# Layer 0 of a four-layer GNN: a third of the running sums on TensorE, and a new order of work for three engines

**Trace summary.** The page is one execution under the profiler, slowest core; times in us unless marked ns, Lnnn a source line. Parts: engine busy times, 40 slices in busy tenths (PEclk is TensorE's granted clock), DMA queues, the critical chain, the costliest instruction groups (busy, mean ns, idle before and its releaser), DMA issues. The chain is left out here.

```text
span 10960.2 us, 166040 instructions
## 1 busy us (share of the span) xinstructions
PE 9234.3 (84%) x41310; PEld 6666.5 (61%) x41310; DVE 9260.5 (84%) x14774; ACT 8253.0 (75%) x16314; POOL 6871.2 (63%) x6233
## 2 busy tenths in 40 slices
PE   5888888888888339997998588888799979988997
PEld 2333333333333137776887477777688858877886
DVE  8999999999999889895555599999588858876886
ACT  4888888888888328885886488888488848876885
POOL 3444444446566437776776677777277757766776
PEclk8888888888878669998999799999799979998998
DMA  3555555555545449996997111111399969987996
GB/s 120 187 187 184 184 186 186 184 186 190 188 178 185 176 134 311 310 311 198 287 287 217 48 46 46 46 46 43 111 338 336 337 191 335 338 287 242 337 338 192
DMA packets 756893, 2256.63 MB, mean 206 GB/s; under 512 B 278665, under 2 KB 426782, under 8 KB 679934
## 3 DMA queue, kind: packets, MB, share of 16 engines
q10 hardware_dynamic: 161280, 1027.68, 25.9%
q1 hardware_dynamic: 395150, 984.91, 25.8%
q0 software_dynamic: 200304, 242.20, 9.9%
HBM read 1321.84 MB, written 932.33 MB: 206 GB/s over the span
## 5 line engine op out<-in xcount | busy, mean ns | idle before, releaser
L617 POOL DMA_INDIRECT h<-in_x,idx x1568 | 1659.7, 1059 | 1742.2 <-DVE PX L759 940.0
L707 ACT ACTIVATE PX<-PX,h 128x16 f32<-128x16 f32 x12544 | 2528.7, 295 | 6.4
L2089 PE MATMUL PS<-mhr,lhs 128*128 128x392 f32 x6272 | 1249.7, 356 | 194.2 <-DVE lhs L2253 194.1
L2056 POOL DMA_INDIRECT myg<-node_table,mix x784 | 1133.6, 1446 | 399.4 <-issue 234.1
L654 PE MATMUL PS<-M,minus_ident 128*128 128x512 f32 x1568 | 1125.6, 838 | 279.6 <-DVE M L743 279.1
L2152 ACT ACTIVATE mhr<-mhb 128x1568 fp32r<-128x1568 bf16 x784 | 1142.0, 1505 | 276.9 <-DVE mhb L2243 237.8
L2089 PEld LDWEIGHTS PS<-mhr,lhs 128*128 128x128 f32 x6272 | 1143.2, 192 | 276.6 <-ACT mhr L2152 217.1
L1568 PEld LDWEIGHTS PS<-every_weight,dstf 128*128 128x128 f32 x8960 | 1214.4, 190 | 116.3 <-DVE dstf L1701 18.4
L1568 PE MATMUL PS<-every_weight,dstf 128*128 128x144 f32 (+1 forms) x8960 | 1243.4, 282 | 6.8 <-DVE dstf L1701 6.3
L642 PE MATMUL PS<-waug,efT 17*128 17x256 f32 x6272 | 985.2, 443 | 147.9 <-DVE e L719 116.6
L642 PEld LDWEIGHTS PS<-waug,efT 17*128 17x128 f32 x6272 | 655.5, 206 | 735.0 <-issue 378.0
(11 more groups left out here) (433 smaller groups left out, 20598.5 us busy)
## 6 DMA issues: line engine op xcount, KB each, us to landing
softmax_maxima<-M SPq DMA_DIRECT2D x196, 1024.0 KB, 4.0
softmax_denominators<-ST SPq DMA_DIRECT2D x196, 1024.0 KB
softmax_numerators<-ST SPq DMA_DIRECT2D x196, 1024.0 KB
one_hot_rows_of_sources<-r0hb ACTq DMA_DIRECT2D x224, 896.0 KB
r1hb<-one_hot_rows_of_sources ACTq DMA_DIRECT2D x224, 896.0 KB
c0hb<-one_hot_rows_of_sources ACTq DMA_DIRECT2D x224, 896.0 KB
c1hb<-one_hot_rows_of_sources ACTq DMA_DIRECT2D x224, 896.0 KB
c2hb<-one_hot_rows_of_sources ACTq DMA_DIRECT2D x224, 896.0 KB
```

The source lines that it names most:

```text
L617: PO.indirect_dma_start(h[b.k][:, q, :], None, io["x"], bass.IndirectOffsetOnAxis(ap=idx[b.k][:, q:q + 1], axis=0))\
L707: act = S.activation(PX[b.k][:, 1, t, D * i:D * i + D], PX[b.k][:, 0, t, D * i:D * i + D], ACT.Copy, scale=h[b.k][:, t, i:i + 1])
L2056: PO.indirect_dma_start(yg[b.k][:, q, :], None, table8, bass.IndirectOffsetOnAxis(ap=ix[b.k][:, q:q + 1], axis=0)).then_inc(m_g[b.k], 16)
L2089: mm = PE.matmul(PS[:, 6 + k, 0:A7 // 2], lhs[(G * b.k + q) % 2][:, 2 * two + r, part, :], hr[(2 * G * b.k + j) % 4][:, r, k * A7 // 2:(k ...
```

**Old kernel.**

| | before |
|---|---|
| median of three runs | 10955.71 us (10955.38 to 10956.51) |
| the profiled execution, its own time | 10961.44 us |
| span of the profile | 10960.2 us |
| busy over the span | VectorE (DVE) 84%, TensorE (PE) 84%, ScalarE (ACT) 75%, GpSimd (POOL) 63% |
| 500 to 600 us, in layer 0 | DVE 99.34 us, PE 82.64 us, ACT 83.02 us, POOL 48.49 us; clock 0.83 |
| 3500 to 3550 us, in layer 0 | DVE 49.37 us, PE 43.64 us, ACT 41.38 us; clock 0.80 |
| 3650 to 3700 us, the end of layer 0's blocks | DVE 38.06 us, PE 16.15 us, ACT 20.17 us |

**Task.**

```python
def _L0_gnn_ref(feat, efeat, W_msg, b_msg, W_attn, b_attn, src, dst):
    w_m = (efeat @ W_msg + b_msg).reshape(E, in_f, -1)      # E x 16 x 16
    w_a = (efeat @ W_attn + b_attn).reshape(E, in_f, -1)
    h_src = feat[src][:, :, None]
    e1 = w_m * h_src
    e2 = w_a * h_src
    seg_max = jax.ops.segment_max(e2, dst, num_segments=N)
    ex = jnp.exp(e2 - seg_max[dst])
    denom = jax.ops.segment_sum(ex, dst, num_segments=N)
    attn = ex / denom[dst]
    ft = jax.ops.segment_sum(e1 * attn, dst, num_segments=N)
    return ft.sum(axis=1)
```

**Modification.** The running sums of a block's first five tiles stay on VectorE. For tiles 5, 6 and 7 TensorE makes them: the identity times the tile's products, plus a diagonal matrix of the edge flags (`keep_diag`) times the sums of the tile ahead, both into one PSUM bank, and ScalarE copies the bank to `ST` (`take_sums`). ScalarE also makes the three diagonals of each block. VectorE multiplies five tiles by the source rows in place of four, and ScalarE three in place of four. The logits less maxima take two PSUM banks in place of four, and two banks hold the new sums. There are two buffers of `ST` in place of four, and two of `e2` in place of one. All three engines take their pieces of blocks b to b-3 in a new order.

```diff
         h = [sb(f"h{k}", [CH, TB0, D], F32, L) for k in range(U0)]
         efT = [sb(f"efT{k}", [128, 2, CH], F32, L) for k in range(U0)]
...
-        ST = [sb(f"ST{k}", [CH, 2, TB0, C2], F32, L) for k in range(U0)]
...
-        e2 = sb("e2", [CH, TB0, C2], F32, L)
+        e2 = [sb(f"e2{k}", [CH, TB0, C2], F32, L) for k in TWO]
...
-        below = PS[0:CH, 4:8, :].rearrange("p b (t c) -> p (b t) c", c=C2)
+        below = PS[0:CH, 4:6, :].rearrange("p b (t c) -> p (b t) c", c=C2)
+        FIRST = 5
+        ON_PE = TB0 - FIRST
+        chained = [[sb(f"keep_diag{k}{q}", [CH, CH], F32, L) for q in range(ON_PE)] for k in TWO]
...
-        OWN = 4
+        OWN = 5
+        l_dg, l_ps, l_sp = sem("l_dg"), sem("l_ps"), sem("l_sp")
...
+        def sum_ps(q):
+            return PS[0:CH, 6 + (q - FIRST) % 2, :]
+
+        def summed(b):
+
+            return (l_sp, b.count(ON_PE, ON_PE)) if ON_PE else (l_s, b.count(TB0, TB0))
...
                 SP.nop(nofuse=True)
                 for c in TWO:
-                    SP.dma_start(s_rows_c[c][:, b.cols(), :], ST[b.k][:, c, :, :]).then_inc(l_st[b.k], 16)
+                    SP.dma_start(s_rows_c[c][:, b.cols(), :], ST[b.k % 2][:, c, :, :]).then_inc(l_st[b.k], 16)
 
...
             def put_back(b, n):
                 PE.wait_ge(l_e2, b.count(2, 1 + n // 2))
-                if due(m := b.on(-1).count(3, 2 - n // 2)):
-                    PE.wait_ge(l_ex, m)
-                PE.matmul(PS[0:CH, 4 + n, :], ident[:, :], e2[:, 2 * n:2 * n + 2, :], start=True, stop=False)
+                if n > 1:
+                    if due(m := b.on(-1).count(3, 2)):
+                        PE.wait_ge(l_ex, m)
+                else:
+                    PE.wait_ge(l_ex, b.count(3, 1))
+                PE.matmul(PS[0:CH, 4 + n % 2, :], ident[:, :], e2[b.k % 2][:, 2 * n:2 * n + 2, :], start=True, stop=False)
 
...
+            def add_products(b, q):
+                PE.wait_ge(l_p, b.count(2, 2))
+                if due(n := b.count(ON_PE, q - FIRST - 1)):
+                    PE.wait_ge(l_sp, n)
+                PE.matmul(sum_ps(q), ident[:, :], PX[b.k][:, :, q, :], start=True, stop=False)
+
+            def add_sums(b, q):
+                PE.wait_ge(l_dg, b.count(1, 1))
+                if q == FIRST:
+                    PE.wait_ge(l_s, b.count(FIRST, FIRST))
+                else:
+                    PE.wait_ge(l_sp, b.count(ON_PE, q - FIRST))
+                PE.matmul(sum_ps(q), chained[b.k % 2][q - FIRST][:, :], ST[b.k % 2][:, :, q - 1, :],
+                          start=False, stop=True).then_inc(l_ps, 1)
+
+            def steps(b, b1, b2, b3):
+                if b:
+                    weigh_logits(b, 0)
+                if b3:
+                    add_sums(b3, 5)
+                if b1:
+                    put_back(b1, 2)
+                    less_maxima(b1, 2)
+                if b:
+                    weigh_logits(b, 1)
+                if b3:
+                    add_sums(b3, 6)
+                if b2:
+                    weigh_messages(b2, 1)
+                if b3:
+                    add_products(b3, 7)
+                if b1:
+                    put_back(b1, 1)
+                if b3:
+                    add_sums(b3, 7)
+                if b1:
+                    less_maxima(b1, 1)
+                    put_back(b1, 0)
+                    less_maxima(b1, 0)
+                if b2:
+                    add_products(b2, 6)
+                    add_products(b2, 5)
+                if b1:
+                    weigh_messages(b1, 0)
+                if b:
+                    put_back(b, 3)
+                    less_maxima(b, 3)
...
             def body(b):
...
+                steps(b, b.before(1), b.before(2), b.before(3))
 
             def last(b):
-                for n in (3, 2, 1, 0):
-                    less_maxima(b, n)
+                steps(None, b, b.before(1), b.before(2))
+                steps(None, None, b, b.before(1))
+                steps(None, None, None, b)
+                PE.wait_ge(*summed(b))
                 search_tensor()
...
-            loop(PE, body, NB0, TB0, first=first, last=last, u=U0)
+
+            loop(PE, body, NB0, TB0, last=last, u=U0)
...
+            def diagonals(b):
+
+                if not ON_PE:
+                    return
+                S.wait_ge(l_fl[b.k], b.slot(16, 16))
+                for q in range(FIRST, TB0):
+                    act = S.activation(chained[b.k % 2][q - FIRST][:, :], ident[0:CH, 0:CH], ACT.Copy, scale=flb[b.k][:, q, 1:2])
+                act.then_inc(l_dg, 1)
+
...
-                S.activation(PX[b.k][:, 0, 4 * half:4 * half + 4, :], below[:, 4 * half:4 * half + 4, :], ACT.Exp).then_inc(l_ex, 1)
+                if due(summed(b.on(-U0))[1]):
+                    S.wait_ge(*summed(b.on(-U0)))
+                S.activation(PX[b.k][:, 0, 4 * half:4 * half + 4, :], below[:, :, :], ACT.Exp).then_inc(l_ex, 1)
+
...
+            def by_source(b, t):
+
+                S.wait_ge(l_ex, b.count(3, 1 if t > 3 else 2))
+                for i in range(D):
+                    act = S.activation(PX[b.k][:, 1, t, D * i:D * i + D], PX[b.k][:, 0, t, D * i:D * i + D], ACT.Copy,
+                                       scale=h[b.k][:, t, i:i + 1])
+                if t == 6:
+                    act.then_inc(l_x, 1)
+
+            def take_sums(b, q):
+                S.wait_ge(l_ps, b.count(ON_PE, q - FIRST + 1))
+                if due(n := (b2 := b.on(-2)).slot(32, 32)):
+                    S.wait_ge(l_st[b2.k], n)
+                S.activation(ST[b.k % 2][:, :, q, :], sum_ps(q).rearrange("p (a c) -> p a c", a=2), ACT.Copy).then_inc(l_sp, 1)
+
+            def steps(b, b1, b2):
+                if b1:
+                    by_source(b1, 6)
+                if b:
+                    exp_half(b, 1)
+                if b2:
+                    take_sums(b2, 6)
+                if b:
+                    by_source(b, 7)
+                if b2:
+                    take_sums(b2, 7)
+                if b:
+                    diagonals(b)
+                    exp_half(b, 0)
+                    by_source(b, 5)
+                    exp_factor(b)
+                if b1:
+                    take_sums(b1, 5)
...
                 if q == 0:
                     V.wait_ge(l_fl[b.k], b.slot(16, 16))
                     V.wait_ge(l_e2, b.count(2, 1))
+                    if due(n := b.on(-2).count(2, 2)):
+                        V.wait_ge(l_le, n)
                     if due(n := (b2 := b.on(-2)).slot(16, 16)):
                         V.wait_ge(l_ms[b2.k], n)
                 if q == 4:
                     V.wait_ge(l_e2, b.count(2, 2))
+                if q == TB0 - 1 and due(n := b.count(1, 0)):
+                    V.wait_ge(l_a, n)
                 if due(n := b.count(TB0, q)):
                     V.wait_ge(l_fw, n)
                 prev = m[:, q - 1, :] if q else M[1 - b.k % 2][:, TB0 - 1, :]
                 V.scalar_tensor_tensor(out=m[:, q, :], in0=prev, scalar=flb[b.k][:, q, 0:1],
-                                       in1=e2[:, q, :], op0=ALU.add, op1=ALU.max).then_inc(l_fw, 1)
+                                       in1=e2[b.k % 2][:, q, :], op0=ALU.add, op1=ALU.max).then_inc(l_fw, 1)
 
             def backward(b, n):
                 q, m = TB0 - 2 - n, M[b.k % 2]
@@ -753,20 +848,20 @@
 
             def exp_by_source(b):
                 P = PX[b.k]
-                V.wait_ge(l_ex, b.count(3, 3))
-                if due(n := b.on(-U0).count(TB0, TB0)):
-                    V.wait_ge(l_s, n)
+                V.wait_ge(l_ex, b.count(3, 2))
+                if due(summed(b.on(-U0))[1]):
+                    V.wait_ge(*summed(b.on(-U0)))
                 V.tensor_tensor(P[:, 1, 0:OWN, :].rearrange("p t (i o) -> p t i o", i=D),
                                 P[:, 0, 0:OWN, :].rearrange("p t (i o) -> p t i o", i=D),
                                 bc(h[b.k][:, 0:OWN, :], D, 3), ALU.mult).then_inc(l_t, 1)
 
             def carried(b):
-                if due(n := b.slot(32, 0)):
-                    V.wait_ge(l_st[b.k], n)
+                if due(n := (b2 := b.on(-2)).slot(32, 32)):
+                    V.wait_ge(l_st[b2.k], n)
                 V.wait_ge(l_ex, b.count(3, 3))
-                if due(n := b.count(TB0, 0)):
-                    V.wait_ge(l_s, n)
-                V.tensor_tensor(ST[b.k][:, :, 0, :], ST[(b.k - 1) % U0][:, :, TB0 - 1, :],
+                if due(summed(b.on(-1))[1]):
+                    V.wait_ge(*summed(b.on(-1)))
+                V.tensor_tensor(ST[b.k % 2][:, :, 0, :], ST[1 - b.k % 2][:, :, TB0 - 1, :],
                                 bc(cf[b.k % 2][:, :], 2, 1), ALU.mult).then_inc(l_q, 1)
...
-                    V.wait_ge(l_s, b.count(TB0, q))
+                    V.wait_ge(l_s, b.count(FIRST, q))
...
+            def steps(b, b1, b2, b3):
+                if b1:
+                    backward(b1, 2)
+                if b3:
+                    sum_step(b3, 4)
```

(135 more changed lines are left out.)

**Estimate beforehand.** VectorE was taken to bound layer 0, TensorE second; blocks of about 16.9 us save 1.1 to 1.2 us 196 times, about 230 us, less some 15 us for filling and draining: 10735 us, range 10620 to 10890 us.

**Outcome.** The kernel now needs 1.7% less time.

| | before | after |
|---|---|---|
| median, four runs each | 10955.54 us (10954.38 to 10956.51) | 10772.76 us (10769.5 to 10777.9) |
| ratio | | 0.9833 (95% interval 0.9822 to 0.9845) |
| the profiled execution, and the span | 10961.44 and 10960.2 us | 10777.9 and 10776.6 us |
| one block of layer 0, mean of 195 | 18.16 us | 17.16 us (170 of them 17.1 us) |
| 1000 to 3000 us: DVE, PE, clock | 1988.34 us, 1677.38 us, 0.81 | 1926.26 us, 1994.38 us, 1.00 |

The kernel became 183 us faster. The first stands at 133.29 us before and at 141.45 us after, the last at 3673.72 and at 3487.82 us: 195 times 0.995 us are 194 us, and the pipeline starts 8 us later.

The account below looks back on a forecast made before the run.

Parts of the forecast that it names:

- VectorE bounds; it loses 1.9 us or a bit less, and alone would allow 16.2 us a block: Layer 0, VectorE: 18.0 us a block, less 2.2 us for three sum steps, plus 0.3 us for a fifth tile.
- ScalarE stays near 15 us: ScalarE, per block: loses sixteen small operations, about 3.2 us, and gains three diagonals and three copies, about as much.
- TensorE at full clock needs about 16.3 us, level with VectorE: TensorE, per block: 11 us before; six more 128x512 matmuls at about 0.9 us each make it the second bound.
- A fuller TensorE keeps most of the high clock; some low-clock time is left: TensorE's clock: mean 0.85 before, but 1.00 in a stretch where it was 99% busy, so mostly high afterwards.
- The allowance of some 0.6 us for low clock and in-order waits: Per block: two engines at 16.2 to 16.3 us, with in-order waits and some low-clock time, give about 16.9 us.
- The strongest way to the other side: TensorE's waits keep its clock near 0.80; its 20.4 us bounds the block, kernel about 11400 us; slower given 0.10.
- 1.1 to 1.2 us off each of 196 blocks: Layer 0: blocks fall to about 16.9 us, a gain of about 230 us over 196 blocks.
- 15 us for filling and draining: Whole pipeline: some 15 us of the gain lost to longer filling and draining.

**Why the prediction was right in direction and range, and short of the block's true price.**

The kernel went from 10955.5 to 10772.8 us. 10735 us was forecast, in 10620 to 10890 us.

**The main cause.** Three sum steps of 0.744 us per block left VectorE, which had been busy 1988 of 2000 us and had set an 18.16 us block; a fifth tile of the multiplication by source rows came back for 0.26 us. The block now takes 17.16 us, and TensorE sets it: it is busy 1994 of 2000 us at a granted clock of 1.00, and its own start-to-start times add to 17.1 us. With the sums put back on VectorE, in the new order and with the fifth tile, the kernel took 10988.7 us and 18.27 us a block, so there is no gain without the moved sums.

**"VectorE bounds; it loses 1.9 us or a bit less, and alone would allow 16.2 us a block."** Right in kind, a little off in size. Where TensorE was lightened by half of the products' work, 167 of 195 blocks took 16.6 or 16.7 us. VectorE thus lost about 1.6 us. A sum step was taken at its length of 0.743 us, but the next operation starts 0.66 us after it, so three are 2.0 us and, less 0.3 us for the fifth tile, about 1.7 us. The base was also short: the whole stage has a mean block of 18.16 us, not the 18.0 us read from counting one operation in 2000 us.

**"ScalarE stays near 15 us."** Near enough: it was busy 1661 of 2000 us before and 1653 after, 15.1 and 14.2 us a block, and it did not bound.

**"TensorE at full clock needs about 16.3 us, level with VectorE."** This is the step that failed. The counts were right, 14 matmuls of 0.86 us and four groups of 17-row matmuls. Missing were the passages between the two kinds, about 0.1 us each, eight in a block: 0.8 us. With the message group moved next to a logits group TensorE's block fell from 17.08 to 16.78 us, and the kernel took 10731.8 us with the same matmuls. Of TensorE being 100% busy the Trainium skill, "Trainium Kernel Development and Optimization", section "Performance Expectations", says that matmul busy time is a bad measure of how near a kernel is to its limit; that reordered kernel agrees, as it took out 0.3 us a block that had counted as busy.

**"A fuller TensorE keeps most of the high clock; some low-clock time is left."** Right, and too cautious: the clock was 1.00 and not 0.81 in layer 0. The allowance of some 0.6 us for low clock and in-order waits stood in for the passages that were not counted, so the forecast of 16.9 us came near 17.16 us for a partly wrong reason.

**The strongest way to the other side**, a clock near 0.80, 20.4 us a block and 11400 us, did not come: TensorE was busy 1994 of 2000 us, so there was hardly any idle time behind which the clock could fall. It was a real danger: with two tiles on TensorE in place of three, 35 blocks took 20.6 or 20.7 us, each at a clock of 0.75 where the short blocks have 1.00, and the kernel took 10894.5 us. With the products' three matmuls left out, 47 blocks took 18.2 or 18.3 us at a clock of 0.91, and the kernel 10764.6 us; with half of that work put back only 3 blocks took 18.4 us, and the kernel took 10695.2 us, at a clock of 1.00. So the low clock, and not the waits that both kernels share, held back the kernel with the products left out. The Trainium skill, "TensorE: Matmul & The Clock Gate", section "Part 1: The HAM clock gate", has activity as what releases the full clock; these runs agree.

**The sum.** The forecast took 1.1 to 1.2 us off each of 196 blocks and 15 us for filling and draining. Measured were 0.995 us off 195 blocks, 194 us, an 8 us later start and some 3 us at the end: 183 us.

**The part of the order.** The forecast gave it no role. In the old order, with the three sum steps left out and nothing added to TensorE, the kernel took 10754.6 us and 17.05 us a block: its four identity matmuls took 6.4 us at the low clock, against 3.4 us at 0.86 us each, and delayed the logits. So moving three sum steps off VectorE would have gained 201 us in the old order at best, and the new order with half of the products' work (16.77 us a block) passes that. While VectorE is full, order and fifth tile together bring nothing; once VectorE is relieved, the new order reached blocks under 17 us where the old one did not. The two kernels also differ in what TensorE and ScalarE do, so the order's part is argued and not measured by itself.

What stays open: what picks the blocks in which the clock falls. With two tiles on TensorE the same 1.58 us wait stands in the fast blocks too, and the falls grow rare in the last quarter of the stage. A kernel with the old order and TensorE's added sums was not tried.

**What to carry to other kernels.**

When work moves to TensorE, add up its start-to-start times in the order in which they will run, with a term for each passage between small-row groups and full matmuls, and put groups of a kind side by side. Take the sum at both clock levels: here a TensorE just filled ran at its full clock, while one relieved to 1.6 or 1.7 us of idle time in a block came out 105 to 110 us above what VectorE's work was estimated to allow (10894.5 against 10790 us, 10764.6 against 10655 us). So judge such a change block by block and not by the total alone. Relief of the busiest engine is worth only the distance to the next one in the present order; here that was 1.0 of 1.6 us.

**What the runs showed of the hardware that was not expected.**

- A passage between groups of four 17-row matmuls and 128-row float32 matmuls of 512 columns costs TensorE about 0.1 us each way (0.96 and 0.95 us against 0.86), and two adjoining groups save another 0.1 us (0.97 against 1.07 us).
- More TensorE work made the kernel faster: 10764.6 us without the products, 10695.2 us with three 256-column matmuls put back per block.
- The clock's falls come in a pattern: in the kernel with two tiles on TensorE, mostly two to four blocks of 17.0 us at a clock of 1.00 and then one of 20.6 us at 0.75, 34 times in the first 144 blocks, and then none in the next 18.
